# Two mixtures of experts in a graph network kernel: token transposes one body ahead, choice weights applied on TensorE, gate products from split features, slot chain interleaved with the expert list

## The chip, the cores and the metric

The kernel runs on one core of a Trainium2 chip. The metric is the device time in microseconds (us) of one launch. The three runs shown before the change gave 1011.22, 1013.12 and 1014.66 us.

## The reference

`x` holds 625 nodes of 256 features, and 10000 edges join them. Four pairs of a graph layer and a feed-forward layer are added to `x`, each on the layer norm of `x`. Two of the feed-forward layers are mixtures of experts, and the change is in them. The second one (16 experts) is this, and the first (8 experts) is the same with exact gelu, no choice weights and no norm behind it:

```python
gate_logits = x @ gate_w + gate_b
topk_vals, topk_idx = jax.lax.top_k(gate_logits, 2)
topk_w = jax.nn.softmax(topk_vals, axis=-1)
h = jax.nn.relu(jnp.einsum('bsh,ehf->bsef', x, w1) + b1)      # 256 -> 512
expert_out = jnp.einsum('bsef,efh->bseh', h, w2) + b2          # 512 -> 256
sel = jnp.take_along_axis(expert_out, topk_idx[:, :, :, None], axis=2)
moe = jnp.sum(topk_w[..., None] * sel, axis=2)
y = x + moe
...
return (y - mu) / jnp.sqrt(var + EPS) * gamma + beta
```

## The kernel before

The program is written by hand: each engine has its own list of instructions, in the order of the code, and engines wait for one another by named semaphores. The 625 nodes stand in five tiles of 125 rows (`NT`, `P`). The stages follow one another: the two relational graph layers take the first 355 us, the first mixture (below: mixture 0) runs from 357 to 463 us of the span, Chebyshev, attention and a weighted graph layer follow to 625 us, the second mixture (mixture 2) runs from 626 to 766 us, and a graph layer and the tree layer end the kernel.

A mixture goes like this.

- **Start.** PE transposes the normed features tile by tile (`features`), ACT and DVE copy them to `XT`, and PE multiplies all five tiles by the gate weights (L922). DVE picks the two best experts of each row, counts the rows of each expert with PE, and works out a list of blocks of 128 rows, each of one expert (`bexp`, `bex`, `bexi`), and then the slot that each row has in the blocks (`place`, `slotf`, `slot`). The semaphore `routed` says that the list is there. From the slots come ten one-hot matrices (L1771), and from them a product on PE (L1089) that gives the tables `token_of` and `target_of`; the semaphore `block_tables` says that these are ready.
- **Bodies.** A body is a loop turn that handles three blocks (a triple) or two (a pair). Mixture 0 here has 3 triples and 2 pairs, mixture 2 has 4 triples and 3 pairs. For a block, Pool gathers 128 token rows from DRAM (`gather`, L570) into `XB`, PE transposes them (`tokens`, L1107, two instructions) and DVE copies the result to `XBT` (L1790); PE multiplies by `W1` (`hidden`, L1120, 16 instructions), ACT applies the function (L782), PE multiplies by `W2` (`outputs`, L1131, 8 instructions), DVE copies to `YB` (L1797) and Pool scatters the 128 rows to DRAM (`scatter`, L575). SP loads `W1` (L484) and `W2` (L490), 512 KB each, into one buffer per position `b` in the body.
- **Which gather may start when.** `XB`, `staged` and the weights have one buffer per position. DVE stages the index column of the next body's block once PE has transposed this body's, and Pool, whose list in each body is the gathers of the next body and then the scatters of this one, gathers it:

```python
with pool.Fori(0, pairs) as i:
    for b in range(2):
        gather_staged(triples * UB + (i * 2 + b), b)
    for b in range(2):
        scatter_staged(triples + i, b)
```

- **End.** PE multiplies the expert biases (L1155), DVE adds them to the residual (L1813), SP and ACT load back the rows of both choices (`collect_rows`, semaphores `collected0` to `collected4`), and DVE adds each, times its choice weight, in two instructions per tile (L1820) ahead of the layer norm (L1455 to L1447).

## Time and profile before

| what | value |
|---|---|
| median of 3 runs (lowest to highest) | 1013.12 us (1011.22 to 1014.66) |
| the profiled execution, its own time | 1013.36 us |
| its span | 1011.6 us |
| PE busy | 819.7 us, 81% of the span |
| DVE, ACT, POOL busy | 480.0, 241.8, 284.5 us |
| granted TensorE clock, mean | 0.902 |
| DMA moved | 132.14 MB, mean 131 GB/s |

The profile is of one execution, and its own time is 1.8 us above its span. The engines are PE (TensorE), DVE (VectorE), ACT (ScalarE), POOL (GpSimd) and SP (SyncE); PEld is PE's weight load, which runs beside its products. A busy share is an average over stages: where a stage loses time is read from the waits, which stand in square brackets behind a row (idle time before it, and what ended it).

### The profile page before, as it was taken

To read this page: it belongs to the slowest core of one execution; us is meant where nothing else is said; L and a number is where in the kernel's file an instruction comes from. 1 tells how busy PE (TensorE), PEld (TensorE's weight loads), DVE (VectorE), ACT (ScalarE), POOL (GpSimd) and SP (SyncE) were. 2 spreads that over 40 slices of the span, in tenths; PEclk is the share of its full clock that TensorE was granted. 3 is DMA by queue.
4 is the path that set the end of the run, shared out by engine and by line. 5 is a ranking of instruction groups with operands and counts; after the bars stand their busy time and mean duration, and the time that the engine had idled before them with its cause. 6 is when DMAs were issued, how large, how long until landed. Compare 5 with 4: busy or idle time off the path is not lost.

```text
span 1011.6 us, 17563 instructions
## 1 busy us (share of the span) xinstructions
PE 819.7 (81%) x4243; PEld 678.1 (67%) x4243; DVE 480.0 (47%) x1442; ACT 241.8 (24%) x697; POOL 284.5 (28%) x285
## 2 busy tenths in 40 slices
PE   4858999989999976957997687389817689899995
PEld 3748887767798666846864566278715476688884
DVE  5118762256555653236558545412264533355553
ACT  1315321249876022320022121022210211000000
POOL 2038787327878404420000000134400002000000
PEclk9979999999999967987988889599957879899998
DMA  6965435526333208860000000399820002899993
GB/s 180 216 175 131 116 89 138 146 70 166 84 85 85 65 17 296 280 175 1 1 0 1 1 0 27 110 290 313 248 61 0 1 1 51 255 301 326 306 306 110
DMA packets 101889, 132.14 MB, mean 131 GB/s; under 512 B 33938, under 2 KB 67631, under 8 KB 101843
## 3 DMA queue, kind: packets, MB, share of 16 engines
q1 hardware_dynamic: 53049, 68.11, 22.1%
q0 software_dynamic: 25296, 31.65, 12.4%
q10 hardware_dynamic: 23498, 31.85, 10.3%
q8 instruction: 19, 0.31, 0.1%
q14 instruction: 27, 0.22, 0.1%
HBM read 114.51 MB, written 16.87 MB: 130 GB/s over the span
## 4 chain that ended last, share of the span: by engine, by line
PE 58%; DVE 12%; POOL 8%; DMA 7%; issue 6%; DVEq 3%; ACT 3%; ACTq 1%; SPq 0%; POOLq 0%
PE PS L922 24%; POOL arena L642 8%; PE PS L968 6%; PE PS L1120 5%; PE PS L978 5%; PE PS L1160 4%; PE PS L1131 4%; DMA arena<-moe_token_rows,arena 2%; DMA relation_table<-arena 1%; DVE bst L1455 1%; DMA arena<-in_L_ffn_w 1%; PE PS L1359 1%; DVE XN L1447 1%; PE PS L1238 1%; ACT arena L737 1%
## 5 line engine op out<-in xcount | busy, mean ns | idle before, releaser
L642 POOL DMA_INDIRECT arena<-relation_table,GI x160 | 196.5, 1228 | 137.9 <-issue 137.9
L922 PE MATMUL PS<-arena,XT 128*125 128x256 f32 x768 | 172.8, 388 | 8.9 <-DMA arena<-in_L_ffn_w2s 3.9
L922 PEld LDWEIGHTS PS<-arena,XT 128*125 128x125 f32 x768 | 146.7, 192 | 34.2 <-issue 10.9
L968 PE MATMUL PS<-arena 125*125 125x313 bf16 x720 | 128.7, 307 | 9.7 <-ACT arena L737 5.9
L1624 DVE TENSOR_SCALAR arena<-io,EF 125x625 bf16<-125x625 f16 x180 | 78.3, 435 | 73.9 <-PE PS L978 31.5
L968 PEld LDWEIGHTS PS<-arena 125*125 125x125 bf16 x720 | 91.3, 139 | 31.4 <-ACT arena L737 13.8
L570 POOL DMA_INDIRECT arena<-moe_token_rows,arena x35 | 33.8, 965 | 262.5 <-DVEq L1774 238.7
L2106 DVE SCALAR_TENSOR_TENSOR arena<-PS,arena 125x256 f32<-125x256 f32 x152 | 73.6, 485 | 68.6 <-PE PS L922 62.3
L978 PE MATMUL PS<-arena 125*125 x360 | 100.3, 394 | 3.5 <-DVE arena L1630 2.4
L737 ACT ACTIVATE arena<-arena,WP 125x125 bf16<-125x125 f32 x270 | 85.6, 391 | 17.6 <-DVE arena L1626 16.0
L922 PE MATMUL PS<-later_w,XT 128*125 128x256 f32 (+2 forms) x280 | 71.0, 411 | 5.0 <-ACT XT L711 4.0
L978 PEld LDWEIGHTS PS<-arena 125*125 125x125 f32 x360 | 58.9, 187 | 19.8 <-issue 15.3
L1120 PE MATMUL PS<-arena 128*128 128x128 f32 x496 | 65.0, 289 | 7.8 <-DVE arena L1790 7.7
L1120 PEld LDWEIGHTS PS<-arena 128*128 128x128 f32 x496 | 62.0, 203 | 10.8 <-issue 9.9
L922 PEld LDWEIGHTS PS<-later_w,XT 128*125 128x125 f32 x280 | 54.1, 197 | 16.7 <-issue 7.2
L1131 PE MATMUL PS<-arena 128*128 128x256 f32 x248 | 57.2, 381 | 2.6 <-ACT arena L782 1.4
L1160 PE MATMUL PS<-arena,graph 125*125 125x256 f32 x250 | 56.0, 381 | 3.9 <-DVE arena L2006 2.1
L1630 DVE TENSOR_SCALAR arena<-io,EF 125x125 f32<-125x125 f16 x102 | 31.6, 326 | 56.1 <-PE PS L978 51.3
L782 ACT ACTIVATE arena<-PS,b1T 128x128 f32<-128x128 f32 x124 | 35.2, 370 | 95.0 <-PE PS L1120 94.6
L1160 PEld LDWEIGHTS PS<-arena,graph 125*125 125x125 f32 x250 | 46.4, 188 | 12.7 <-DVE arena L2006 2.5
L681 ACT ACTIVATE std<-mv,eps 125x1 f32<-125x1 f32 x45 | 13.1, 294 | 169.9 <-DVE mv L1457 169.9
L909 PE MATMUL PS<-ident,XN 125*128 125x125 f32 x56 | 12.9, 346 | 48.1 <-DVE XN L1447 46.8
(405 smaller groups left out, 967.0 us busy)
## 6 DMA issues: line engine op xcount, KB each, us to landing
arena<-in_L_ffn_w2s SPq DMA_DIRECT2D x76, 256.0 KB, 4.1
arena<-in_L_ffn_w2s ACTq DMA_DIRECT2D x76, 256.0 KB, 4.2
arena<-in_L_ffn_w SPq DMA_DIRECT2D x36, 512.0 KB, 6.4
arena<-in_L_ffn_W SPq DMA_DIRECT2D x26, 512.0 KB, 5.1
relation_table<-arena ACTq DMA_DIRECT2D x40, 240.0 KB
arena<-relation_table,GI POOLq DMA_INDIRECT x160, 4.3
graph<-in_edge_attr SPq DMA_DIRECT2D x1, 2400.0 KB
arena<-in_L_gnn_W SPq DMA_DIRECT2D x4, 512.0 KB, 7.9
```

The source lines that it names most:

```text
L570: pool.indirect_dma_start(out=XB[:, b, :], out_offset=None, in_=token_rows[tag], in_offset=bass.IndirectOffsetOnAxis(ap=rows, axis=0)).the ...
L642: pool.indirect_dma_start(out=MSG[:, c, :], out_offset=None, in_=tables[layer], in_offset=bass.IndirectOffsetOnAxis(ap=GI[:, c:c + 1], axi ...
L737: last = act.activation(OHB[:, b, i, 0:P], OHF[:, b, :], ACT.Copy, scale=WP3[:, i, bass.ds(c + b, 1)])
L782: act.activation(HT[:, b, m, :], hidden_slot(b, m), func, bias=b1T[:, bass.ds(e * MH + (b1off + m), 1)]).then_inc(sem("hidden"), 1)
L922: last = pe.matmul(dst, XT[:, k, rows(t)], w[:, k, :] if n is None else w[:, k, n], start=start and k == 0, stop=stop_ and k == KD - 1, sk ...
L968: last = pe.matmul(PS[0:P, bank, 0:c1 - c0], OHB[:, b, i, 0:P], OHS[:, b, c0:c1], start=False, stop=False, skip_group_check=True)
L978: return pe.matmul(acc, OHF[:, b, :], MSG[:, bass.ds(c, 1), :], start=False, stop=False, skip_group_check=True)
L1120: last = pe.matmul(hidden_slot(b, m), W1[:, b, k, m * 128:m * 128 + 128], XBT[:, b, k, :], start=(k == 0), stop=(k == KD - 1), skip_group_ ...
L1131: last = pe.matmul(PS[:, 5 + b, 0:D], HT[:, b, m, :], W2[:, b, m, :], start=(m == 0), stop=(m == MH - 1))
L1160: last = pe.matmul(dst, mat[:, j, rows(i)], rhs(j), start=(j == 0), stop=stop_ and j == NT - 1, skip_group_check=True)
L1624: v.tensor_scalar(OHS[:, b, 0:N], io16[:], EF[:, 0, col], None, ALU.is_equal)
L2106: v.scalar_tensor_tensor(out=own, in0=PS[0:P, u, 0:D], scalar=CL[:, t, bass.ds(i * TU + u, 1)], in1=own, op0=ALU.mult, op1=ALU.add).then_i ...
```

## The change

It has five parts, all in the two mixtures.

1. **Transposes one body ahead.** The first two blocks are transposed before the loop. Inside a body PE transposes the next body's first block ahead of `outputs(i, 1)` in a triple and of `outputs(i, 0)` in a pair, and the second one product group later. DVE's list follows: it stages both index columns at the head of the body. Pool gathers a third block in the last triple too.
2. **Loads.** SP's second and third load of a triple now stand behind a wait for the first gather of that body (`x_block_in0`), and the last three behind one for the third gather (`x_block_in2`); each expert number is read just ahead of its loads. SP alone issues the ten collecting transfers. Three gathers that only fill `YB` in mixture 0 take 16 rows each, not 128.
3. **Choice weights on TensorE.** DVE builds ten diagonal matrices (`choice_weight`, mixture 2 only; mixture 0 uses the identity), and PE adds both choices onto the bias products in PSUM, two instructions per tile. DVE then needs one addition per tile.
4. **Gate products from split features.** ACT copies tiles 0 to 2 of both halves, DVE copies tiles 3 and 4, and the products of the first tiles stand behind ACT's copy alone.
5. **Slot chain interleaved.** DVE's steps from `blocks` to `slot` run beside those that make the expert list, and `routed` comes behind both.

The core of the diff:

```diff
                 with sp.Fori(0, triples) as i:
-                    expert = [block_expert(sp, i * UB + b, second) for b in range(UB)]
-                    load_w1(i, 0, expert[0])
-                    load_w1(i, 1, expert[1])
-                    load_w2(i, 0, expert[0])
-                    sp.wait_ge(sem("x_block_in2"), (i + before[2]) * 16 + 16)
+                    expert = block_expert(sp, i * UB, second)
+                    load_w1(i, 0, expert)
+                    sp.wait_ge(sem("x_block_in0"), (i + before[0] + second) * 16 + 16)
                     sp.sem_inc(sem("seen"), 1)
-                    load_w1(i, 2, expert[2])
-                    load_w2(i, 1, expert[1])
-                    load_w2(i, 2, expert[2])
+                    other = block_expert(sp, i * UB + 1, second)
+                    load_w1(i, 1, other)
+                    load_w2(i, 0, expert)
+                    sp.wait_ge(sem("x_block_in2"), (i + before[2] + second) * 16 + 16)
...
-                collect_rows(sp, tag, triples, pairs, before, (0, 2, 4))
+                collect_rows(sp, tag, triples, pairs, before, range(NT))
...
+            def split_features(fi):
+
+                for t in range(NT):
+                    pe.wait_ge(sem("xn_ready"), NT * fi + t + 1)
+                    for k in range(KD):
+                        dst = PS[:, k, rows(t)] if t < 3 else PS[:, 2, k * 2 * P + (t - 3) * P:k * 2 * P + (t - 2) * P]
+                        last = pe.transpose(dst, XNk[:, t, k, :], ident[0:P, 0:P])
+                    if t in (2, NT - 1):
+                        last.then_inc(sem("xt_mm"), 1)
...
+                split_features(fi)
+                pe.wait_ge(sem("xt_ready_act"), 2 * fi - 2)
+                for t in range(NT):
+                    if t == 3:
+                        pe.wait_ge(sem("xt_ready"), fi - 1)
                     last = rowprod(PS[0:P, 7, t * ne:t * ne + ne], wg, t)
...
+                tokens(0, 0)
+                tokens(0, 1)
                 with pe.Fori(0, triples) as i:
-                    tokens(i, 0)
-                    tokens(i, 1)
                     hidden(i, 0, i * UB, UB)
-
                     tokens(i, 2)
                     hidden(i, 1, i * UB + 1, UB)
                     outputs(i, 0, i * UB)
                     hidden(i, 2, i * UB + 2, UB)
+                    tokens(i + 1, 0)
                     outputs(i, 1, i * UB + 1)
+                    tokens(i + 1, 1)
                     outputs(i, 2, i * UB + 2)
                 with pe.Fori(0, pairs) as i:
-                    tokens(triples + i, 0)
-                    tokens(triples + i, 1)
                     hidden(triples + i, 0, triples * UB + i * 2, 2)
                     hidden(triples + i, 1, triples * UB + (i * 2 + 1), 2)
+                    tokens(triples + i + 1, 0)
                     outputs(triples + i, 0, triples * UB + i * 2)
+                    tokens(triples + i + 1, 1)
                     outputs(triples + i, 1, triples * UB + (i * 2 + 1))
...
+                for t in range(NT):
+                    pe.wait_ge(sem(f"collected{t}"), 32 * (second + 1))
+                    for k in range(2):
+                        last = pe.matmul(PS[0:P, t, 0:D], choice_weight[:, k, t, :] if second else ident[0:P, 0:P], YG[:, k, t, :],
+                                         start=False, stop=(k == 1), skip_group_check=True)
+                    last.then_inc(sem("bias_mm"), 1)
...
+                v.scalar_tensor_tensor(out=GWK[:, 0, :, 0:ne], in0=blocks[:, 3, 0:ne].unsqueeze(1).to_broadcast([P, NT, ne]), scalar=float(BS),
+                                       in1=PS[0:P, 6, 0:NT * ne].rearrange("p (t e) -> p t e", e=ne), op0=ALU.mult, op1=ALU.add)
...
+                    for k in range(2):
+                        for t in range(NT):
+                            last = v.tensor_scalar(choice_weight[:, k, t, :], ident[0:P, 0:P], gwt[:, t, 2 + k:3 + k], None, ALU.mult)
...
+            def collect(t, second, base, total):
+
+                v.wait_ge(sem("bias_mm"), (NT + 1) * second + 2 + t)
+                v.tensor_tensor(total[:, t, :], PS[0:P, t, 0:D], base[:, t, :], ALU.add)
```

PE's list in a pair body of mixture 0, before: the two transposes of each block (L1107) stand at the head, then the `W1` products (L1120), then the `W2` products (L1131; the four of block 1 are left out here).

```order
L1107 MATMUL PS<-ident,arena 128x128 [waits x_block_in0]
L1107 MATMUL PS<-ident,arena 128x128
L1107 MATMUL PS<-ident,arena 128x128 [waits x_block_in1]
L1107 MATMUL PS<-ident,arena 128x128
L1116 ISA [waits w1_in0]
L1117 ISA [waits xbt]
L1120 MATMUL PS<-arena 128x128 [waits hidden]
L1120 MATMUL PS<-arena 128x128 x7
...
L1128 REGISTER_ALU [waits w2_in0]
L1130 REGISTER_ALU [waits y_out0]
L1131 MATMUL PS<-arena 128x256 [waits hidden]
```

The same place now, from the `W1` products of the second block on. L1124 is a transpose and now belongs to the next body's block, L1137 is a `W1` product and L1148 a `W2` product.

```order
L1137 MATMUL PS<-arena 128x128 [waits hidden]
L1137 MATMUL PS<-arena 128x128 x7
L1122 ISA
L1124 MATMUL PS<-ident,arena 128x128 [waits x_block_in0]
L1124 MATMUL PS<-ident,arena 128x128
L1147 REGISTER_ALU [waits y_out0,w2_in0]
L1148 MATMUL PS<-arena 128x256 [waits hidden]
...
L1124 MATMUL PS<-ident,arena 128x128 [waits x_block_in1]
L1124 MATMUL PS<-ident,arena 128x128
L1147 REGISTER_ALU [waits y_out1,w2_in1]
L1148 MATMUL PS<-arena 128x256 [waits hidden]
```

The waits for the gathers `x_block_in0` and `x_block_in1` moved from the head of the next body to the middle of this one, ahead of both groups of `W2` products. Pool's list in a pair body is as it was: the next body's two gathers (L576 now), then this body's two scatters (L581).

```order
L576 DMA arena<-moe_token_rows,arena 128x256 [waits index_staged]
L603 ISA
L576 DMA arena<-moe_token_rows,arena 128x256 [waits index_staged]
L609 ISA
L581 DMA moe_expert_rows<-arena 5090x256 [waits y_out0]
L581 DMA moe_expert_rows<-arena 5090x256 [waits y_out1]
```

The gather that PE waits for in a body's middle is the one that Pool issues behind the last scatter of the body before. SP's list in a triple body of mixture 0, before: L484 loads `W1`, L490 loads `W2`.

```order
L484 DMA arena<-in_L_ffn_W 128x1024
L484 ISA [waits w1_free1]
L484 DMA arena<-in_L_ffn_W 128x1024
L490 DMA arena<-in_L_ffn_W 128x4x256 [waits w2_free0]
L498 ISA
L484 ISA [waits x_block_in2,w1_free2]
L484 DMA arena<-in_L_ffn_W 128x1024
L490 DMA arena<-in_L_ffn_W 128x4x256 [waits w2_free1]
L490 DMA arena<-in_L_ffn_W 128x4x256 [waits w2_free2]
```

And now (L486 loads `W1`, L492 loads `W2`, L371 reads an expert number):

```order
L486 DMA arena<-in_L_ffn_W 128x1024
L498 ISA
L371 ISA [waits x_block_in0]
L371 TENSOR_LOAD bexi
L371 ISA x2
L486 ISA [waits w1_free1]
L486 DMA arena<-in_L_ffn_W 128x1024
L492 DMA arena<-in_L_ffn_W 128x4x256 [waits w2_free0]
L371 ISA [waits x_block_in2]
L371 TENSOR_LOAD bexi
L371 ISA x2
L486 ISA [waits w1_free2]
```

Two loads, `W1` of block 1 and `W2` of block 0, moved behind the wait for the first gather of the same body.

## Rows read from the trace of the kernel before

**Rows 1.** Page, part 2: granted clock of 40 slices of the span, in tenths

```profile
PEclk9979999999999967987988889599957879899998
```

**Rows 2.** Chain of waits, a triple body of mixture 2: start, us, what

```profile
679.88 3.47 PE PS L1131 x16
...
684.52 2.05 PE PS L1120 x16
686.57 0.23 PE PS L1107 x2
686.80 1.79 PE PS L1120 x16
...
692.10 3.47 PE PS L1131 x16
```

**Rows 3.** Timeline, a pair body of mixture 2: start, us, engine, line

```profile
712.87 3.62 PE L1131 MATMUL PS<-arena 128*128 128x256 f32 x16
...
718.07 3.83 PE L1120 MATMUL PS<-arena 128*128 128x128 f32 x32 [1.11 <-DVE arena L1790]
719.06 0.99 POOL L570 DMA_INDIRECT arena<-moe_token_rows,arena  x1 [0.31 <-issue]
...
721.74 3.62 PE L1131 MATMUL PS<-arena 128*128 128x256 f32 x16
```

**Rows 4.** Line L570, the 8 gathers of 673 to 702 us (triples, mixture 2)

```profile
DMA to landing us min/median/max: 4.9/5.9/7.1
```

**Rows 5.** Line L570, the 6 gathers of 710 to 730 us (pairs, mixture 2)

```profile
DMA to landing us min/median/max: 2.7/4.7/6.7
```

**Rows 6.** Line L570, the 4 gathers of 428 to 440 us (pairs, mixture 0)

```profile
DMA to landing us min/median/max: 3.6/4.0/4.6
```

**Rows 7.** Timeline, start of the bodies of mixture 2

```profile
645.28 0.94 SPq L484 DMA_DIRECT2D arena<-in_L_ffn_w  x2
...
646.76 0.99 POOL L570 DMA_INDIRECT arena<-moe_token_rows,arena  x1 [201.59 <-DVEq L1774]
...
654.62 3.78 PE L1120 MATMUL PS<-arena 128*128 128x128 f32 x16
...
665.93 1.99 PE L1131 MATMUL PS<-arena 128*128 128x256 f32 x8 [1.38 <-ACT arena L782]
...
669.10 1.99 PE L1131 MATMUL PS<-arena 128*128 128x256 f32 x8 [1.18 <-DMA arena<-in_L_ffn_w]
```

**Rows 8.** Timeline, start of the bodies of mixture 0

```profile
380.18 3.41 DVE L1598 TENSOR_REDUCE dis<-graph 125x5 f32<-125x3125 f32 x1
...
387.42 3.78 PE L1120 MATMUL PS<-arena 128*128 128x128 f32 x16 [0.31 <-DVE arena L1790]
```

**Rows 9.** Timeline, gate products and slot chain of mixture 2

```profile
626.89 3.21 PE L922 MATMUL PS<-wg,XT 128*125 128x16 f32 x20 [0.55 <-ACT XT L688]
...
640.24 0.33 DVE L1751 TENSOR_TENSOR place<-arena,one_hot 125x160 f32<-125x160 f32 x1
...
641.28 0.17 DVE L1757 TENSOR_SCALAR arena<-slot 125x10 int32<-125x10 int32 x1
```

**Rows 10.** Timeline, end of mixture 0

```profile
451.01 1.05 DVE L1820 SCALAR_TENSOR_TENSOR X<-arena,gwt,X 125x256 f32<-125x256 f32 x2 [5.10 <-DMA arena<-moe_expert_rows]
...
460.81 0.43 DVE L1455 BATCH_NORM_STATS2 bst<-X 125x6 f32<-125x256 f32 x1
```

**Rows 11.** Chain of waits, layer norm behind attention, one DVE addition per tile

```profile
599.80 0.43 DVE bst L1455
...
601.53 0.43 DVE bst L1455
```

**Rows 12.** Stretches: A:B, us, busy (x) of PE, PEld, DVE, ACT, POOL, then PEclk, DMA share, GB/s

```profile
216.00:218.50 2.50, 0.00 (x0) 0.00 (x0) 0.00 (x0) 1.39 (x5) 0.00 (x0) 1.00 0.67 172
218.50:221.00 2.50, 2.45 (x10) 2.16 (x11) 0.48 (x2) 1.73 (x6) 0.92 (x1) 0.51 0.01 3
221.00:224.00 3.00, 2.61 (x16) 2.22 (x14) 1.89 (x6) 2.01 (x7) 2.39 (x3) 0.84 0.28 52
...
696.70:709.20 12.50, 11.54 (x79) 10.75 (x79) 2.86 (x13) 3.43 (x12) 5.07 (x6) 1.00 0.99 336
```

More of the change, by code:

```diff
@@ L583, in experts @@
                 if second:
-                    for b in range(2):
-                        pool.wait_ge(sem(f"x_block_in{b}"), before[b] * 16 + 16)
+                    pool.wait_ge(sem("x_block_in2"), before[2] * 16 + 16)
                 pool.sem_inc(sem("seen"), 1)
@@ L606, in scatter_staged @@
                     scatter(b)
-                with pool.Fori(0, triples - 1) as i:
+                with pool.Fori(0, triples) as i:
                     for b in range(UB):
@@ L612, in experts @@
                         scatter_staged(i, b)
-                pool.wait_ge(sem("index_staged"), triples * UB + done)
-                pool.sem_inc(sem("seen"), 1)
-                for b in range(2):
-                    gather(staged[:, 0, b:b + 1], b)
-                for b in range(UB):
-                    scatter_staged(triples - 1, b)
                 with pool.Fori(0, pairs) as i:
@@ L790, in experts @@
                         hidden(triples + i, b, triples * UB + (i * 2 + b))
-                collect_rows(act, tag, triples, pairs, before, (1, 3))
             if stop > 0:
@@ L1103, in tokens @@
                 def tokens(turn, b):
-                    pe.wait_ge(sem(f"x_block_in{b}"), (turn + before[b]) * 16 + (32 if second and b < 2 else 16))
+                    pe.wait_ge(sem(f"x_block_in{b}"), (turn + before[b] + second) * 16 + 16)
                     for k in range(KD):
@@ L1114, in hidden @@
                     pe.wait_ge(sem(f"w1_in{b}"), (turn + before[b]) * 16 + 16)
-                    pe.wait_ge(sem("xbt"), block + done + 1)
+                    pe.wait_ge(sem("xbt"), block + done + (2 * second + 1))
                     pe.wait_ge(sem("hidden"), (block + done) * MH + (UB - recent + 1) * MH)
@@ L1668, in relational, with experts @@
                     finish(4)
-            def experts(second, ne, bg, soft, base, total):
+            def experts(second, ne, bg, soft):
                 v.wait_ge(sem("route_mm"), 2 * second + 1)
```

113 lines of the change are left out of this document (61 added, 52 removed).

## The prediction

> **What bounds the kernel now.** I read the page first, for the stages and for where the clock falls; the low digits of the clock row are where PE stops and starts again, and both mixtures begin and end in such places [rows 1]. Then the chain of waits through both mixtures: inside the bodies it is PE almost throughout, at their start it is gathers and weight loads, at their end DVE. Then the timeline of single bodies, to see what each wait ends on, and the landing times of the gathers. All times are in us; T is the end of a body's last output products.
>
> A triple body lasts 12.22 from T to T, from 683.35 to 695.57. Of this PE stands still or transposes for 1.17 at the head, from T to 684.52 [rows 2]. A pair body lasts 8.87, from 716.49 to 725.36, with 1.11 idle at the head [rows 3]. There are 5 triples behind the first of each mixture, and 5 pairs; one of each stands here for its kind. In the head PE waits for DVE's copy of the transposed tokens. That is the wait that the first part of the change removes.
>
> **Part 1, triples.** Without the wait, PE's own work in a triple is three hidden groups of 1.79, three output groups of 1.73 and three transposes of 0.23, 11.25 in all [rows 2]; the gain would be 0.97. But the transposes of the next body's first block now stand ahead of `outputs(i, 1)`, at T + 3 × 1.79 + 0.23 + 1.73 = T + 7.3, and need the gather. Pool issues that gather behind the last scatter of the body before, and the scatter behind DVE's copy of the last outputs: 719.06 against T = 716.49 is T + 2.57 [rows 3], the same in the triples. Gathers of the triples land 4.9 to 7.1 after issue, median 5.9 [rows 4]; the first of a body is at the low end, since fewer loads are in flight, and I take 5.4. It lands at T + 8.0, PE waits 0.7, and the body is 2.57 + 5.4 + 0.45 (transposes from a standstill, between 0.23 and 0.7) + 1.73 + 0.23 + 1.73 = 12.1. That is 0.1 less than now. Bounds for five bodies: 4.9 gives 11.6, 3 in all gained; 7.1 gives 13.8, 8 in all lost. Term: **-0.6**.
>
> The loads are held back in the same bodies. The transfers already run at a share of 0.99 and 336 GB/s in the last triple [rows 12], so a shorter body could not be fed much faster: six loads of 0.52 MB, three gathers and three scatters of 0.13 MB are 3.9 MB, and at 336 GB/s that is 11.7. This bounds the gain from the other side and costs nothing at 12.1.
>
> **Part 1, pairs.** Here the same move stands much closer to the gather. PE's hidden groups end at T + 3.6 (3.83 for both, less a slow first instruction [rows 3]), and now PE waits for the next body's first gather ahead of both output groups. The gather is issued at T + 2.57 and lands 2.7 to 6.7 later, median 4.7 in mixture 2 [rows 5], 4.0 in mixture 0 [rows 6]; the first one of each body again stands below the second, so I take 4.2. It lands at T + 6.8, PE has been idle for 3.2, and the body is 2.57 + 4.2 + 0.5 + 1.73 + 0.23 + 1.73 = 10.96 against 8.87: 2.1 lost, five times. The last pair waits too, for a block that nobody uses. Pool's next gather is behind the scatter that is behind these outputs, so nothing catches up. Bounds: 2.7 gives 9.5 (3 lost in all), 6.7 gives 13.5 (23 lost). Term: **+10.5**.
>
> **The clock in those gaps.** PE stood still from 216.0 to 218.5 and the granted clock was 1.00; in the next 2.5 it was 0.51, which is the 1.2 GHz level, and 0.84 in the 3 behind that, so about 3.4 at half rate [rows 12]. At half rate sixteen hidden products take 3.78 [rows 7], at full rate 1.79 [rows 2]; such a drop costs about half its length, 1.7. The gap in a pair is 3.2, longer than this 2.5, but it comes after 7 of unbroken work, and where in it the clock falls I can't read. I count three drops of five: **+5.1**; the bounds are none and five (0 to 8.5).
>
> A rule of the Trainium skill speaks on this point: "TensorE: Matmul & The Clock Gate", section on HAM oscillation, says that waits for transfers of a few us between short groups of products put PE back at half rate at every tile. By it all five gaps would drop, and the sum would stand 3.4 higher; the row above agrees for one gap.
>
> **Part 2 and 5 and 4, the start of mixture 2.** Gate products start 0.55 after the transposes end, waiting for the last copy [rows 9]; with the copies split, the first three tiles' products start at once: -0.5. The slot steps from the start of `place` at 640.24 to 641.28 take 1.04 behind the expert list [rows 9]; now they run beside it, but `place` and the sum over it lengthen steps that were shorter: -0.5 (bounds 0.2 and 0.8). The first gather moves from 646.76 to 645.8. Its tokens came late enough for the first hidden products to start 7.9 behind it, next to three weight loads; now only one is issued ahead of it, and I take 3.5, between the 2.7 and the 6.7 of other gathers [rows 5]. With the second gather 1.3 later and transposes of 0.7, the first hidden products start near 651.9, not 654.62 [rows 7]: -2.7. DVE's ten new scalings of 125 columns lie ahead of it: at 1.09 ns per column of the 3.41 reduction [rows 8] they are 0.14 to 0.3 each, 3 at most, and DVE has nothing else to do while the gathers fly; they would cost up to 1 if the gathers came faster than I think. In the first body PE then waited 1.38 and 1.18 ahead of the last two output groups [rows 7]: the weights were late (the first wait is put down to ACT, which was done long before). In the code they stand behind the third gather; now that gather lands near 652, and five loads, 2.6 MB, take 7.8 at 336 GB/s, to about 660, where the last was waited for until 669.10. Both waits go: -2.5. The two transposes that moved into the body cost +0.5. Term: **-4.7** (bounds -2 and -5.7).
>
> **The start of mixture 0.** The same -0.5 from the gate and a small part of the slot chain, then fewer transfers beside the gathers. But DVE is busy with a 3.41 reduction from 380.18 and small work behind it [rows 8], so PE can hardly start its hidden products ahead of 385.5 in place of 387.42: -1.9, and +0.4 for the transposes that moved in. Term: **-1.5** (bounds -0.5 and -2.2).
>
> **Part 3, the ends.** DVE started on the first collected tile at 451.01, and the last statistics began at 460.81, 9.8 later [rows 10]. Now PE adds both choices first (two products at half rate, 0.8 to 1.2, then DVE's addition): the first statistics start 1.7 behind the landing; the others follow at 1.2 once and then at the 1.73 of the norm behind attention, which has the same one addition per tile [rows 11]: 1.7 + 1.2 + 3 × 1.73 = 8.1. That is -1.7; and the first tile's rows no longer share the queues with ACT's: -0.5 (bounds 0 and 1). PE is idle here, so its ten products cost nothing; if PE were needed, they would be 4. The biases were already hidden behind the last scatter. Twice -2.2: **-4.4** (bounds -2.5 and -6).
>
> **Sum.** -0.6 + 10.5 + 5.1 - 4.7 - 1.5 - 4.4 = +4.4. On the profiled execution's own time, 1013.36, that is 1017.8; it is 0.24 above the median of the three runs, which is nothing. About 0.3%, 3.0, is what a measurement of this kernel can tell from no change.
>
> **Rivals.**
> - *The clock holds in the pairs.* For: the work around the gap is dense, and only one row shows a drop after so short a gap. Against: that row. Then +5.1 falls away: 1012.7, no difference.
> - *The gathers land early; the kernel gets faster.* The mechanism is the landing time in a pair. The longer body leaves the transfers more room, and one gather did land in 2.7 [rows 5]. The other terms give -11.2; a pair loses its landing time minus 2.1. Under 3.8 (and then the gap is under 2.8, and the clock more likely holds) the sum is under -3.0, which decides. At 3.0 it is -11.2 + 4.5 = -6.7: 1006.7. Against: in the pairs `W1` of the next body is now asked for 1.1 sooner after T, just when the gather goes out.
> - *Every gap drops, or the loads are late too.* All five drops and landings at the medians, 4.7: +8.5 + 13 - 11.2 = +10.3, 1023.7. For: the loads of a triple are held until T + 8, and `W1` of block 1 is wanted 6 later. Against: in the steady triples nothing waited for a load.
> - *The change doesn't do what it says*, since the wait at the head goes to another place: this is the forecast itself in the triples.
>
> **Chances and numbers.** The forecast 0.40, of which 0.06 falls within 0.3%; the clock holds 0.25, of which 0.05 falls under -0.3%; early gathers 0.20; all late 0.15. That is faster 0.25, same 0.26, slower 0.49. The forecast's own range is 1014 to 1021. To hold 8 in 10 it reaches down to the early gathers and up into the last case: 1006.5 to 1024.
>
> **What would show it.** In the profile after, PE's transposes in a pair should wait 2.5 to 4 for a gather, and pairs should last 10 to 12.5 from T to T; the clock of the pair stretches should be under 1.00. Triples should stay at 11.8 to 12.5, with a short wait for a gather in their middle. The first hidden products of mixture 2 should start about 6 behind the first gather's issue, not 7.9, with no wait for weights in the first body. The statistics at the ends should be 1.73 apart. The forecast is wrong if the gathers of the pairs land in under 3.8, or if the triples lose or gain more than 0.5 each.

## The result and the profile after

The changed kernel is slower: 1029.78 us, the median of four runs (1026.52 to 1031.65), against 1013.34 of the kernel before, measured beside it (1011.22 to 1014.66). The ratio is 1.0161, 95% interval 1.0129 to 1.0193, which is 16.4 us. The forecast was 1017.8 in a range up to 1024: the side was right, the size was not, and the time lies outside the range.

The profiled execution took 1030.54 us, its span is 1028.8, 17.2 more than before. The clock row of the page of the changed kernel, against [rows 1]:

```profile
PEclk9979999999999969988998788699786969999998
```

Most digits differ because the stages now stand up to 17 us later. The one that shows the change is the slice of 720 to 746 us, the pairs of mixture 2: 9 before, 7 now. The next rows are stretches of mixture 2 (columns as in [rows 12]): for the kernel before its triples behind the first and its pairs,

```profile
671.10:707.80 36.70, 34.52 (x236) 32.12 (x236) 8.45 (x36) 10.29 (x36) 16.07 (x17) 1.00 0.93 305
707.80:734.80 27.00, 23.45 (x157) 21.28 (x156) 5.91 (x24) 6.86 (x24) 11.75 (x13) 1.00 0.80 235
```

and for the changed kernel the same two:

```profile
676.80:714.40 37.60, 34.56 (x237) 32.16 (x236) 8.90 (x36) 10.29 (x36) 17.61 (x19) 1.00 0.88 302
714.40:752.90 38.50, 28.51 (x157) 24.82 (x155) 6.28 (x24) 8.14 (x25) 11.77 (x13) 0.82 0.50 160
```

PE did the same 157 products in the pairs, but took 28.51 us for them and not 23.45, at a clock of 0.82, and stood idle for 9.99, not 3.55. The transfers ran at a mean share of 0.50, before 0.80, so over the whole stretch there was room for them. In the gaps themselves they were busy: the share is 0.89 in the one shown below, where the gather flies beside weight loads. The table gives all stretches of the two profiled spans, each the difference of two times in the timelines; T0 is the T of a mixture's first body. The gate products themselves start sooner behind the last features in the changed kernel, by 0.9 in mixture 0 and 0.7 in mixture 2. This gain lies in the rows "up to" the gate, while the forecast has it with the starts.

| stretch | before | after | difference | forecast |
|---|---|---|---|---|
| up to the gate products, mixture 0 | 360.6 | 361.4 | +0.9 | |
| gate products to T0, mixture 0 | 40.4 | 37.8 | -2.6 | -1.5 (with the gate start) |
| 5 triples behind the first, both mixtures | 61.4 | 63.4 | +2.0 | -0.6 |
| 5 pairs, both mixtures | 44.3 | 63.2 | +18.9 | +15.6 (10.5 and 5.1) |
| last T to the next stage, both | 53.3 | 50.9 | -2.4 | -4.4 |
| stages between, up to the gate of mixture 2 | 163.0 | 162.4 | -0.6 | |
| gate products to T0, mixture 2 | 44.2 | 44.8 | +0.6 | -4.7 (with the gate start) |
| rest | 244.5 | 244.9 | +0.4 | |

A pair of mixture 2 in the timeline of the changed kernel, against [rows 3]; L1137 is a hidden product, L1124 a transpose, L1148 an output product, L576 a gather, L581 a scatter:

```profile
714.21 3.73 PE L1137 MATMUL PS<-arena 128*128 128x128 f32 x32
715.62 0.97 POOL L581 DMA_INDIRECT moe_expert_rows<-arena  x1 [0.95 <-DVE arena L1828]
...
716.90 0.99 POOL L576 DMA_INDIRECT arena<-moe_token_rows,arena  x1 [0.30 <-issue]
...
721.53 0.70 PE L1124 MATMUL PS<-ident,arena 128*128 128x128 f32 x2 [3.59 <-DMA arena<-moe_token_rows,arena]
722.02 3.62 PE L1148 MATMUL PS<-arena 128*128 128x256 f32 x8
725.43 0.64 PE L1124 MATMUL PS<-ident,arena 128*128 128x128 f32 x2
...
725.86 2.56 PE L1148 MATMUL PS<-arena 128*128 128x256 f32 x8
```

T is 714.38. The gather goes out at T + 2.52, behind the scatter, and PE has its tokens 4.63 later. The eight output products behind the gap take 3.41 up to the next transposes, at full clock 1.73. The same place in stretches: the idle one, the one behind it, and then the gap of the last pair and what follows:

```profile
718.00:721.50 3.50, 0.00 (x0) 0.00 (x0) 0.00 (x0) 1.14 (x4) 0.96 (x1) 0.84 0.89 325
721.50:725.00 3.50, 3.47 (x9) 2.86 (x10) 0.49 (x2) 0.00 (x0) 0.00 (x0) 0.50 0.06 26
...
746.00:749.00 3.00, 0.31 (x2) 0.31 (x3) 0.00 (x0) 2.42 (x5) 0.96 (x1) 1.00 0.45 74
749.00:753.00 4.00, 4.00 (x21) 3.31 (x21) 1.38 (x6) 0.00 (x0) 0.79 (x1) 1.00 0.06 12
```

The longest of the gaps, in the first pair of mixture 0:

```profile
433.09 0.51 PE L1124 MATMUL PS<-ident,arena 128*128 128x128 f32 x2 [4.45 <-DMA arena<-moe_token_rows,arena]
433.43 3.40 PE L1148 MATMUL PS<-arena 128*128 128x256 f32 x8
```

Three of the five gaps (4.45, 3.59 and 3.52 idle) ended at the 1.2 GHz level, and two (3.06 and 2.88) at 2.4. The three bodies lasted 13.89, 14.05 and 13.82, the two others 10.82 and 10.64. Less its gap, a body without a drop is 7.76 both times; the three others are 9.44, 10.46 and 10.30, so a drop cost 1.7, 2.7 and 2.5. That splits the 18.9 of the pairs: 6.9 is the clock, and 12.0 is the wait less what the heads of the bodies gained.

The rule on HAM oscillation of the Trainium skill ("TensorE: Matmul & The Clock Gate") has waits of a few us for transfers put PE back at half rate at every tile; the trace agrees for three of the five.

A triple, against [rows 2]: here the gather is late as well, by less.

```profile
679.33 0.99 POOL L576 DMA_INDIRECT arena<-moe_token_rows,arena  x1 [0.30 <-issue]
...
684.97 0.51 PE L1124 MATMUL PS<-ident,arena 128*128 128x128 f32 x2 [0.85 <-DMA arena<-moe_token_rows,arena]
```

The start of mixture 2, against [rows 7]; L486 loads `W1` and L492 `W2`, L763 is the last of five loads of ACT for the tree layer:

```profile
650.25 7.66 ACTq L763 DMA_DIRECT2D later_w<-in_L_ffn_b1s  x1
650.56 0.99 POOL L576 DMA_INDIRECT arena<-moe_token_rows,arena  x1 [198.52 <-DVEq L1798]
...
656.03 0.70 PE L1124 MATMUL PS<-ident,arena 128*128 128x128 f32 x2 [6.64 <-DMA arena<-moe_token_rows,arena]
...
657.36 0.38 SPq L492 DMA_DIRECT2D arena<-in_L_ffn_w  x1
657.77 3.78 PE L1137 MATMUL PS<-arena 128*128 128x128 f32 x16
...
663.77 2.05 PE L1137 MATMUL PS<-arena 128*128 128x128 f32 x16 [1.79 <-DMA arena<-in_L_ffn_w]
...
667.69 1.99 PE L1148 MATMUL PS<-arena 128*128 128x256 f32 x8 [1.87 <-DMA arena<-in_L_ffn_w]
```

PE still has its tokens only 5.47 behind the gather's issue (6.35 before), although two fewer weight loads run beside it, and the loads that were held back for it are then waited for, 1.79 and 1.87. From the start of the gate products to T0 the three parts are: up to the gather's issue 18.52 (before 19.87), from there to the first hidden products 7.21 (7.86), and from there to T0 19.03 (16.47). What the first two gained, the first body lost.

The end of mixture 0, against [rows 10]; L1180 are the choice products:

```profile
457.00 6.52 PE L1180 MATMUL PS<-arena,ident 125*125 125x256 f32 x20 [4.88 <-DMA arena<-moe_expert_rows]
459.11 0.42 DVE L1855 TENSOR_TENSOR X<-PS,X 125x256 f32<-125x256 f32 x1 [8.16 <-PE PS L1180]
459.61 0.43 DVE L1480 BATCH_NORM_STATS2 bst<-X 125x6 f32<-125x256 f32 x1
...
466.58 0.43 DVE L1480 BATCH_NORM_STATS2 bst<-X 125x6 f32<-125x256 f32 x1
```

From landing to the last statistics are 9.6 us (457.00 to 466.58); before they were 9.8 (451.01 to 460.81). The steps are shorter, but the first comes 2.6 behind the landing where it came 1.2 behind.

### The profile page after: what moved, and what is told of

Its sections match the earlier page's. It is cut to its first block, busy times and chain, and to the rows that moved or that the text cites. A ratio compares the mean times of both kernels' runs of the same rounds, so it can differ in the third digit from the quotient of the medians.

```text
span 1028.8 us, 17665 instructions
## 1 busy us (share of the span) xinstructions
PE 838.2 (81%) x4291; PEld 692.5 (67%) x4291; DVE 473.2 (46%) x1433; ACT 240.6 (23%) x697; POOL 287.1 (28%) x287
## 4 chain that ended last, share of the span: by engine, by line
PE 54%; DMA 12%; DVE 11%; POOL 8%; issue 7%; DVEq 3%; ACT 2%; ACTq 1%; SPq 0%; POOLq 0%; PEldq 0%
PE PS L935 21%; POOL arena L641 8%; PE PS L981 6%; DMA arena<-moe_token_rows,arena 6%; PE PS L1148 5%; PE PS L991 4%; PE PS L1187 4%; DMA relation_table<-arena 2%; PE PS L1137 2%; DMA arena<-in_L_ffn_w2s 2%; DVE bst L1480 1%; DVE XN L1472 1%; PE PS L1384 1%; PE PS L1124 1%; DMA arena<-in_L_ffn_w 1%
## 5 line engine op out<-in xcount | busy, mean ns | idle before, releaser
L576 POOL DMA_INDIRECT arena<-moe_token_rows,arena x37 | 35.8, 967 | 252.4 <-DVEq L1798 233.9
L742 ACT ACTIVATE arena<-arena,WP 125x125 bf16<-125x125 f32 x270 | 84.9, 391 | 17.7 <-DVE arena L1656 16.4
L935 PE MATMUL PS<-later_w,XT 128*125 128x256 f32 (+2 forms) x280 | 73.1, 420 | 5.0 <-ACT XT L716 4.0
L1148 PE MATMUL PS<-arena 128*128 128x256 f32 x248 | 65.3, 410 | 2.5 <-DMA arena<-in_L_ffn_w 1.9
L1137 PE MATMUL PS<-arena 128*128 128x128 f32 x496 | 63.2, 285 | 3.1 <-DMA arena<-in_L_ffn_w 2.0
L1137 PEld LDWEIGHTS PS<-arena 128*128 128x128 f32 x496 | 61.9, 201 | 5.3 <-issue 2.2
L581 POOL DMA_INDIRECT moe_expert_rows<-arena x31 | 31.1, 1003 | 88.3 <-DVE arena L1828 86.7
L1148 PEld LDWEIGHTS PS<-arena 128*128 128x128 f32 x248 | 49.1, 209 | 9.4 <-ACT arena L787 2.9
```

Source lines behind the costliest of these rows:

```text
L576: pool.indirect_dma_start(out=XB[:, b, :], out_offset=None, in_=token_rows[tag], in_offset=bass.IndirectOffsetOnAxis(ap=rows, axis=0)).the ...
L742: last = act.activation(OHB[:, b, i, 0:P], OHF[:, b, :], ACT.Copy, scale=WP3[:, i, bass.ds(c + b, 1)])
L935: last = pe.matmul(dst, XT[:, k, rows(t)], w[:, k, :] if n is None else w[:, k, n], start=start and k == 0, stop=stop_ and k == KD - 1, sk ...
L1137: last = pe.matmul(hidden_slot(b, m), W1[:, b, k, m * 128:m * 128 + 128], XBT[:, b, k, :], start=(k == 0), stop=(k == KD - 1), skip_group_ ...
L1148: last = pe.matmul(PS[:, 5 + b, 0:D], HT[:, b, m, :], W2[:, b, m, :], start=(m == 0), stop=(m == MH - 1))
```

## The experiments

All ratios are to the kernel before, measured on the same chip; "bodies" are read from each profiled execution, from T to T. Medians of different groups of runs carry some 2 us of scatter.

**1. The order in the pairs put back.** PE's list of the changed kernel, with DVE's in the same order:

```diff
                 with pe.Fori(0, pairs) as i:
                     hidden(triples + i, 1, triples * UB + (i * 2 + 1), 2)
-                    tokens(triples + i + 1, 0)
                     outputs(triples + i, 0, triples * UB + i * 2)
-                    tokens(triples + i + 1, 1)
                     outputs(triples + i, 1, triples * UB + (i * 2 + 1))
+                    tokens(triples + i + 1, 0)
+                    tokens(triples + i + 1, 1)
```

> The changed kernel, with the pairs alone put back: in a pair PE transposes the next body's two blocks behind both output groups, and DVE's list follows; all else stays changed. Theory A (the wait for the next body's gather, put ahead of the output groups of a pair, costs the wait itself and the clock): the five pair bodies go back from 63.2 us together to some 45, the clock in them stays at 1.00, and the time is 1029.8 - 18 = 1011 to 1013, level with the kernel before. Rival B (the transfers of a pair are slower in the changed kernel, because weight loads are asked for earlier, and PE would wait for them in any order): the bodies stay above 11 us, and no more than 5 us come back, 1025.

Measured: 1014.12 us, 0.9998 (0.9975 to 1.0021). The three pairs of mixture 2 lasted 7.03, 9.75 and 9.15, at clock 1.00; the last two still waited for gathers, at the body's head:

```profile
712.30:738.30 26.00, 23.41 (x155) 21.08 (x154) 5.72 (x22) 8.12 (x25) 11.61 (x13) 1.00 0.80 240
```

That is all of the loss back, 16 us, by one edit of order. Theory A holds, but not to the letter: in mixture 0 a late second gather held this profiled execution up once, the clock fell there, and that pair took 14.84. The profiled execution (1017.64) is 3.5 above the median, so the median tells more than the one span.

**2. The order in the triples put back too.** The same edit in the triples.

> As the run with the pairs' order put back, and in the triples too PE transposes the next body's two blocks behind all three output groups. Theory A: the move is worth nothing or loses in the triples as well (12.36 to 12.93 us from body to body against 12.22 to 12.26 before, 2 us in all), so this is 1 to 3 us faster than the pairs alone, about 1009. Rival B (the triples are longer because weight loads are held behind the gathers, not because of the transposes): no difference to the pairs alone, or up to 3 us slower, since the head of 1.17 us comes back in five bodies.

Measured: 1011.64, 0.9973 (0.9954 to 0.9992), 2.5 less than with the pairs alone, with intervals that overlap. The triples of mixture 2 lasted 11.97, 11.96 and 11.97: shorter than the changed kernel's 12.36 to 12.64, and than the 12.22 to 12.26 of before. At the head of a body PE's order is now that of before, and DVE's list is not: the copies of index columns (`stage`) no longer stand ahead of the copies to `XBT`. This small part of the change does gain, about 0.25 a triple in mixture 2; it isn't the loads, since run 4, with SP's loads of before, has the same 11.96 and 11.97. One triple of mixture 0 took 13.93 in this profile, so the median holds more than these three.

**3. PE kept busy in the gap.**

```diff
                     hidden(triples + i, 1, triples * UB + (i * 2 + 1), 2)
+                    for u in range(14):
+                        pe.matmul(PS[:, 1, 384:512], ident[:], ident[:], start=True, stop=True, skip_group_check=True)
                     tokens(triples + i + 1, 0)
```

> The changed kernel, with fourteen extra products of 128 columns (0.22 us each, 3.1 us) on PE in each pair body, ahead of the transposes that wait for the gather; their result is used by nobody. The gather is waited for as before. Theory A: of the 18.9 us that the pairs lost, the granted clock is a part of its own. With PE busy in the gap the clock stays at 1.00 in all five pairs, each lasts 10.6 to 10.9 us, and the three that dropped (13.8 to 14.1) give back 3.1 each: 9 us less, 1020 to 1021. Theory A2: only the two output groups behind the gap ran at half rate, worth 1.6 a body: 5 us less, 1025. Rival B (those three bodies were long because their gathers and loads landed late, and the clock only followed): no less than 1029; if the extra products stand in the way, more.

Measured: 1024.9, 1.0087 (1.0058 to 1.0115), 7.5 us below the changed kernel by the ratios and 4.9 by the medians. The profiled execution was the slowest of the five, 1030.26, so only its pairs are read here: together 59.6, in the changed kernel 63.2. A pair of mixture 2:

```profile
718.40 3.73 PE L1137 MATMUL PS<-arena 128*128 128x128 f32 x32
...
721.10 0.99 POOL L576 DMA_INDIRECT arena<-moe_token_rows,arena  x1 [0.30 <-issue]
721.98 3.29 PE L1167 MATMUL PS<-ident 128*128 128x128 f32 x28
...
726.02 0.51 PE L1124 MATMUL PS<-ident,arena 128*128 128x128 f32 x2 [0.76 <-DMA arena<-moe_token_rows,arena]
726.37 1.89 PE L1148 MATMUL PS<-arena 128*128 128x256 f32 x8
```

The gather was as late (4.92 behind its issue, 4.63 in the changed kernel), and the body lasted 11.65 in place of 14.05, the next 11.99 in place of 13.82. With the gathers' lateness taken off, that is 2.7 and 2.5 for the two drops, the same that the gaps above give; of the 2.7, 1.68 are the first output group and 0.67 the second. One drop stayed, in mixture 0 (14.55), and the scatter is too wide to choose between the totals of A and A2. B falls: the gathers were no earlier, and the bodies were shorter.

**4. SP's loads put back as well.** Left of the change are the choice products, the split features and the interleaved slot chain.

> As the run with both orders put back, and SP's loads of a triple in the order of before as well: both W1 and the first W2 at once, the other three behind the third gather. Left of the change are the choice weights on TensorE, the split features and the interleaved slot chain. Theory A (in the first body of mixture 2 PE waits 1.8 for W1 and 1.9 for W2 because their loads are held behind the first gather): these waits shrink or go, the first body is 2 to 4 us shorter, and the time is 1006 to 1008. Rival B (the first gather lands later when more loads go out ahead of it, as before, by what the held loads save): within 1 us of the run with the orders alone.

Measured: 1010.47, 0.9959 (0.9936 to 0.9981); 1.2 us below the second run, less than the scatter. In the profiled execution (1017.04, the slowest of nine) gate to T0 of mixture 2 was 46.1, so nothing was gained there: PE had its tokens 6.44 behind the gather's issue, and waited 2.44 and 0.58 for the `W2` of the last two blocks, as the kernel before did (1.38 and 1.18 [rows 7]). Rival B, as far as this can tell.

**5. Part 3 alone on the kernel before.** The diff of part 3, without SP taking over ACT's collecting transfers.

> The kernel before, with part 3 of the change alone: bias products and both choices on PE, one addition of DVE per tile; the collecting transfers stay shared by SP and ACT as before. Theory A (each end gains 1.1 to 1.3 us, as the changed kernel's profile shows, since DVE has one addition in place of three steps per tile): 2 to 2.5 us faster than before, of which the ends of both mixtures show half each. Rival B (the gain at the ends came from SP alone issuing the collecting transfers, tile by tile): no difference to before, within 0.5 us.

Measured: 1014.19, 1.0013 (0.9993 to 1.0034): nothing gained. From the last T to the last statistics are 17.9 us in mixture 0 and 18.8 in mixture 2, before 17.9 and 18.4. Run 4, with SP as the only collector, has 16.7 and 18.5, and the changed kernel 16.8 and 17.1. The choice products alone therefore gain nothing here. In mixture 0 four profiles with SP as the only collector (the changed kernel, runs 1, 2 and 4) have 16.7 to 17.0, against 17.9 in the two without; that the collecting transfers are the reason is argued from these, not isolated, and mixture 2 scatters from 17.1 to 18.6.

**6. Transposes one output group later**, on the changed kernel with SP's loads of before. The triple's part is shown; the pairs and DVE's list follow it.

```diff
                     hidden(i, 2, i * UB + 2, UB)
-                    tokens(i + 1, 0)
                     outputs(i, 1, i * UB + 1)
-                    tokens(i + 1, 1)
+                    tokens(i + 1, 0)
                     outputs(i, 2, i * UB + 2)
+                    tokens(i + 1, 1)
```

> The changed kernel with SP's loads in the order of before, and each transpose of the next body one output group later: in a triple the first block behind the second output group and the second behind the third, in a pair the first behind the first output group and the second behind the second. Theory A (a gather lands 6.8 to 8 us behind the end of the last body; PE reaches the transposes of a triple at 9.0 and those of a pair at 5.3): no wait in the triples, which come to 11.3 to 11.7 us, limited by transfers; in the pairs a wait of 1.5, 9.2 us per body and the clock mostly held. Sum against the run with the orders and loads of before (1010.5): triples 5 x -0.4, pairs between -0.5 and +0.5 each: 1006 to 1010. Rival B (any wait in front of an output group drops the clock in the pairs): 1015.

Measured: 1011.15, 0.9975 (0.9953 to 0.9996). Most triples came to 11.2 to 11.6 without a wait, as A has it, but one of mixture 2 took 13.05 with its weights late, and the first pairs took 10.87 and 11.23, with waits of 2.34 and 2.17 for gathers and a part of the work behind them at the lower clock (output groups of 2.66 and 3.19, not 1.89). The gain of the triples went into the pairs: the total is above A's range.

**7 and 8. The gathers one body further ahead.** PE's order is that of the changed kernel. What moves is when a gather is asked for: DVE stages the index right behind its copy of the tokens, and Pool issues the gather ahead of that body's scatter. The pair's part is shown; the triples are changed alike. Run 7 also has SP's loads in the order of before, run 8 those of the changed kernel.

```diff
 # DVE, pair body
-                    stage(triples * UB + (i * 2 + 2), 0)
-                    stage(triples * UB + (i * 2 + 3), 1)
                     tokens(triples + i + 1, 0)
+                    stage(triples * UB + (i * 2 + 4), 0)
                     outputs(triples + i, 0, triples * UB + i * 2)
                     tokens(triples + i + 1, 1)
+                    stage(triples * UB + (i * 2 + 5), 1)
                     outputs(triples + i, 1, triples * UB + (i * 2 + 1))
 # Pool, pair body
                     for b in range(2):
-                        gather_staged(triples * UB + (i * 2 + b), b)
-                    for b in range(2):
+                        gather_staged(triples * UB + (i * 2 + (b + 2)), b)
                         scatter_staged(triples + i, b)
```

> The changed kernel's order on PE (transposes of the next body ahead of the output groups) with SP's loads in the order of before, and with the gathers one body further ahead: DVE stages the index of the body after the next right behind its copy of the next body's tokens, and Pool issues each gather in front of the scatter of the same body, not behind the scatters of the last one. Theory A (the order on PE was right, and lost only because the gather was asked for 2.57 us behind the end of the body before): no transposes wait, a triple takes 11.3 to 11.7 us and a pair 7.6 to 7.9, the clock stays at 1.00, and the time is 1000 to 1004. Rival B (gathers and loads share the queues so that a gather asked for earlier only lands later, or the weights do): pairs stay at 8.7 to 10 us with waits for W1 or W2, 1008 to 1012.

> As the run with the gathers ahead, with SP's loads in the changed kernel's order (the second and third load of a triple behind the first gather). Theory A (holding the loads costs only in the first body of mixture 2, where PE then waits for W1 and W2, and nothing in the steady bodies): 1 to 2 us slower than the run with the gathers ahead. Rival B (the held loads let the first gathers land earlier, which is worth as much): the same within 1 us.

Measured: 1001.55, 0.9882 (0.9853 to 0.9911), and 1000.84, 0.9873 (0.9844 to 0.9902). Theory A of run 7 holds for both: run 8 differs from the changed kernel by this edit alone, and takes 2.8% less time. In the profiled execution of run 7 two triples and the pair behind them:

```profile
676.90:699.50 22.60, 22.60 (x159) 21.37 (x158) 5.73 (x24) 6.86 (x24) 11.91 (x13) 1.00 0.97 327
699.50:707.10 7.60, 7.60 (x54) 7.02 (x53) 1.94 (x8) 2.29 (x8) 3.45 (x5) 1.00 0.88 288
```

PE is never idle in them: 11.23 and 11.24 per triple, 7.74 for the pair. Other bodies took up to 12.5 and 9.7, where weights or ACT came late, with the transfers at a share of 0.97 in the triples shown. Run 8's loads are hardly held in mixture 2: its wait counts gathers, and one more gather of mixture 0 has been counted, so it asks for the first `W2` at once. The two runs therefore don't tell what holding the loads costs; they agree within 1 us.

**9 and 10. The tree layer's loads moved** behind the norm that follows mixture 2, on runs 8 and 7:

```diff
 # ACT
-                    tree_constants()      # at the start of mixture 2, behind `routed`
...
                 features(7)
+                tree_constants()
                 stats(8)
```

> As the run with the gathers ahead and the held loads (1000.8, 0.9873 of before), with ACT's five loads for the tree layer moved from the start of mixture 2 to the time behind the last norm ahead of the tree layer. They are issued from 642 to 657 us of the span, just when the first gathers and weights of mixture 2 are on their way. Theory A (what kept the start of mixture 2 at 44 to 45 us from gate to T0, whatever SP did, are these loads beside the first gathers and weights): gate to T0 falls from 44.6 to 41 or less, the waits for W1 (1.4) and W2 (2.0) shrink, 2 to 4 us faster. Rival B (the landing of the gather and the held weight loads themselves set it): gate to T0 stays above 44 and the time within 1 us.

> As the run with the gathers ahead and the loads of before (1001.6), with ACT's five loads for the tree layer moved in the same way. Theory A (the tree's loads were in the way): 2 to 4 us faster than with them at the start, and 0 to 2 better than the same with held loads, since W1 and W2 are then asked for at once. Rival B: as above, no difference.

Measured: 997.34, 0.9848 (0.9818 to 0.9878), and 998.39, 0.9842 (0.9806 to 0.9878): 2.5 and 4 us less by the ratios. Each interval overlaps that of the run it is built on; what speaks for a gain is that both go the same way and that the profiles show where. Gate to T0 fell from 44.8 to 39.3 in the first and from 43.1 to 41.6 in the second (its profiled execution, 1006.53, is the slowest of six). Of run 8, with the tree's loads at the start:

```profile
635.64 11.16 ACTq L765 DMA_DIRECT2D later_w<-in_L_ffn_b1s  x1
...
642.47 1.43 PE L1126 MATMUL PS<-ident,arena 128*128 128x128 f32 x4 [7.69 <-DMA arena<-moe_token_rows,arena]
...
652.55 2.05 PE L1139 MATMUL PS<-arena 128*128 128x128 f32 x16 [1.38 <-DMA arena<-in_L_ffn_w]
...
656.81 3.22 PE L1150 MATMUL PS<-arena 128*128 128x256 f32 x8 [1.98 <-DMA arena<-in_L_ffn_w]
```

and of run 9 the same two product groups, with no wait:

```profile
636.96 0.96 POOL L576 DMA_INDIRECT arena<-moe_token_rows,arena  x1 [197.75 <-DVEq L1799]
...
642.66 0.70 PE L1125 MATMUL PS<-ident,arena 128*128 128x128 f32 x2 [6.95 <-DMA arena<-moe_token_rows,arena]
...
651.92 1.95 PE L1138 MATMUL PS<-arena 128*128 128x128 f32 x16
...
653.94 1.89 PE L1149 MATMUL PS<-arena 128*128 128x256 f32 x8
```

The first gather is a little faster (5.70 from issue to PE, in run 8, from 636.04 to 642.47, 6.43), but the second isn't, and the first hidden products start no sooner behind the issue: 7.87, in run 8 7.74. What goes are the waits for weights, 1.38 and 1.98, and the slow products behind the second of them (3.22, now 1.89). So the weights, more than the gather, felt the tree's loads.

**11 and 12. PE kept busy at the ends** by eighteen products behind the bias products; run 11 on run 8, run 12 on run 9.

```diff
+                for u in range(18):
+                    pe.matmul(PS[:, 7, 0:128], ident[:], ident[:], start=True, stop=True, skip_group_check=True)
                 for t in range(NT):
                     pe.wait_ge(sem(f"collected{t}"), 32 * (second + 1))
```

> As the run with the gathers ahead and the held loads, with eighteen extra products of 128 columns (some 4 us) on PE behind the bias products at both ends, while the collected rows are on their way. Theory A (part 3 gained nothing because the products that apply the choices start at 1.2 GHz, so that DVE's first addition comes 2.1 us behind the landing and one of the later ones waits too): the products run at full rate, the first statistics start 1.4 behind the landing, all are 1.63 apart, and each end is 1 to 1.3 us shorter: 2 to 2.5 us faster. Rival B (the additions wait for something else, the landing of each tile's rows): no difference.

> The run with the gathers ahead and held loads, with the tree's loads later and PE kept busy at the ends. Theory A for both: the gains add up, 4 to 6 us below 1000.8, so 995 to 997. Rival: each is worth nothing, 1000 to 1001.

Measured: 1000.78, 0.9868 (0.9837 to 0.9899), no gain, and 995.52, 0.9817 (0.9789 to 0.9844), which is 1.8 us or 0.3% below run 9, with intervals that overlap. In run 11 the products do run at full rate, four in 1.13, and the first addition comes 1.2 behind the landing; the next tile's rows are then late:

```profile
447.15 1.13 PE L1184 MATMUL PS<-arena,ident 125*125 125x256 f32 x4
448.32 0.42 DVE L1866 TENSOR_TENSOR X<-PS,X 125x256 f32<-125x256 f32 x1 [7.68 <-PE PS L1184]
...
449.38 4.25 PE L1184 MATMUL PS<-arena,ident 125*125 125x256 f32 x16 [1.10 <-DMA arena<-moe_expert_rows]
```

So the half-rate start of the choice products was hidden behind the rows that were still to land. Run 12 is the fastest kernel of this study, 18 us below the kernel before and 34 below the changed one. Its own step over run 9, products that only keep PE busy, isn't shown to gain anything.

## Why the prediction was right in its direction and wrong in its size

- **Pairs, the wait for the gather (+10.5).** Right in mechanism and nearly in size. The gathers went out at T + 2.5 to 2.6, once at T + 3.2 (the scatter ahead was late), and landed 3.8 to 4.8 later (4.2 taken), and the two bodies without a drop lasted 10.82 and 10.64 (10.96 forecast). Runs 1 and 8 show it from two sides: take the wait away by order, or by an earlier gather, and the loss is gone. Of the 18.9, 12.0 are this term. The forecast set each pair against 8.87; the five of before are 8.64 to 9.45, and their mean happens to be that.
- **The clock in those gaps (+5.1).** Three of five was right; the price of a drop, 1.7, was mis-sized. It counted half of one slow stretch of 3.4 [rows 12]. Here the drops cost 1.7, 2.7 and 2.5, 6.9 in all: in two of the three the clock stayed low into the second output group. Run 3 agrees for these two.
- **The start of mixture 2 (-4.7).** This step failed, and it is the largest single miss: +0.6 measured, -0.1 with the earlier gate products. The gather did go out earlier, by more than forecast (1.35 behind the gate products, and 0.7 from their start). But it was taken to land in 3.5 once fewer weight loads went ahead of it, and it needed 5.47. The profiles say what held loads are worth: PE had its tokens 5.5 to 5.8 behind the issue in the four with the two loads held (the changed kernel, runs 1 to 3), 6.1 to 6.8 in the seven with them asked for at once (before, runs 4 to 8 and 11), and 5.7 to 5.8 in runs 9, 10 and 12, with the loads at once and the tree's loads gone. So the hold brought the gather some 0.9 sooner, not 2.9. The Trainium skill's fit for a transfer issued by GpSimd ("DMA: Bandwidth & Descriptors", section on the anatomy of one DMA) gives an estimate of 2.3 us for 0.13 MB; no first gather of mixture 2 came near it, and the measurement decides. Then the two waits for weights were to go, and they only moved, to `W1` and `W2` of the first two blocks, whose loads SP now held back. ACT's loads for the tree layer, which start 3 to 4 us ahead of the gather in both kernels, were not in the working at all; without them the stretch is 39.3 in run 9 and 38.9 in run 12, 5 less than before, but 41.6 in run 10.
- **Triples (-0.6).** +2.0 measured. Landings of 5.6 to 6.2 behind the issue in place of 5.4 make a body of 8.16 + 4.20 = 12.36 (684.97 and 689.17 against T = 676.81), and up to 12.93. The forecast's form was right, and its bound of 7.1 showed how steep the step is: every 0.1 of a landing is 0.1 of a body. The floor of 11.7 that the forecast put under a triple for its transfers doesn't hold: runs 7 to 12 have triples of 11.23.
- **The ends (-4.4).** -2.4 measured. The first statistics came 2.6 behind the landing, not 1.7, since a tile's two choice products at half rate took until DVE could start 2.1 behind it. Run 5 gained nothing with this part alone, and run 11 shows that rows land tile by tile, about as fast as DVE takes them.
- **The start of mixture 0 (-1.5).** -2.6 from the gate products to T0, and 0.9 more from their earlier start: better by 2.0, for a reason that no run isolates.

The five misses add up: +3.3 in the pairs, +4.6 at the start of mixture 2, +2.6 in the triples, +2.0 at the ends, -2.0 at the start of mixture 0, and +2.3 in the stretches that the change doesn't touch make 12.8, which is 1030.5 less 1017.8 to 0.1. The larger ones all go one way: three terms took a landing time at the favourable side of the rows.

## What to carry to other kernels

Moving a step that consumes a transfer ahead gains only where the transfer has landed by then, so the request has to move too. Here the same order on PE lost 16 us with the gather asked for behind the scatter, and with the index staged and the gather issued as soon as the buffer was free the whole was 13 us faster than before. When a wait is moved in front of long work, count with it what the clock does in the stretch behind it; and at a stage's start list every queue that is busy, those of other stages' loads too.

## What the runs showed of the hardware

- The length of a gap alone did not decide the clock. Gaps of 3.06 and 2.88 us ended at 2.4 GHz in the changed kernel, while a gap of 1.98 in run 3 and one of 2.17 in run 6 were followed by output groups of 3.28 and 3.19, at a granted clock of 0.56 and 0.57:

```profile
436.85 0.50 PE L1124 MATMUL PS<-ident,arena 128*128 128x128 f32 x2 [1.98 <-DMA arena<-moe_token_rows,arena]
437.19 3.28 PE L1148 MATMUL PS<-arena 128*128 128x256 f32 x8
```

```profile
709.46 0.50 PE L1120 MATMUL PS<-ident,arena 128*128 128x128 f32 x2 [2.17 <-DMA arena<-moe_token_rows,arena]
709.80 3.19 PE L1144 MATMUL PS<-arena 128*128 128x256 f32 x8
```

- A gather of 128 rows of 1 KB took 5.5 us from its issue to PE at the start of mixture 2 in the changed kernel and 5.7 in run 9, though just ahead of the landing the traffic had fallen to 91 GB/s in the one and stayed at 350 in the other. In the changed kernel:

```profile
654.00:656.00 2.00, 0.00 (x0) 0.00 (x0) 0.00 (x0) 0.00 (x0) 0.06 (x1) 0.50 0.28 91
```

and in run 9:

```profile
640.50:642.60 2.10, 0.00 (x0) 0.00 (x0) 0.00 (x0) 0.00 (x0) 0.04 (x1) 0.50 1.01 350
```

- PE and the transfers can be full at once: in the three triples behind the first of mixture 2 in run 12 PE is busy for 33.80 of 33.80 us, and the transfers run at 339 GB/s and a share of 1.01.

```profile
659.60:693.40 33.80, 33.80 (x235) 31.67 (x234) 8.55 (x36) 10.29 (x36) 17.49 (x19) 1.00 1.01 339
```
